# The first attention of a two-layer kernel: a third group of each tile summed by TensorE, and a tile's output copied from PSUM by VectorE

## The chip, the cores and the metric

The kernel runs on one core of a Trainium2 chip. The metric is the device time of one execution in microseconds. Engines are called TensorE (PE in the rows, PEld for its weight loads), VectorE (DVE), ScalarE (ACT), GpSimd (POOL) and SyncE (SP).

## The reference, as far as it matters here

Layer 0 normalizes an image of 256 channels and 64 x 64 places, forms q, k and v, and runs an attention of 8 heads over all S = 4096 places with d = 32. Layer 1 follows with another attention and an expert layer; the change doesn't touch them.

```python
q = _l2norm(q)
k = _l2norm(k)
attn = jnp.einsum('bhsd,bhtd->bhst', q, k) * temperature[None]
attn = jax.nn.softmax(attn, axis=-1)
out = jnp.einsum('bhst,bhtd->bhsd', attn, v)
```

## The kernel before

`attention_0` does this softmax attention for all heads. It is split into 16 runs (8 heads, two halves of the queries each), a run into 4 tiles of 512 queries, and a tile into 8 groups (`GROUPS`) of 512 keys. A group is two units of 256 keys. The order of every engine is written out by hand in one loop over runs and groups, and semaphores hold the engines together:

- **TensorE.** `scores` (L618) makes one unit of scores in two PSUM banks. There is a ring of three such pairs of banks (`RING_S`), so a unit waits until the exponential three places before it is done. `weighted` (L631) multiplies a group's exponentials with the values, into the tile's output bank, two groups later (`LAG`). `summed` (L643) adds up a group's exponentials with a matrix of ones, for the groups in `PE_SUMS`, into the tile's sum bank. Per group the order is: first unit, weighted product of the group two before, second unit, and the sum of that same earlier group if it has one.
- **ScalarE** turns each unit into exponentials (L520), in a ring of 4 groups in SBUF (`RING_P`), and copies a tile's finished output from PSUM to `outT` (L508, behind the third unit of the next tile).
- **VectorE** sums the other groups: the first of a tile into `acc` (L578), each further one by a pair of adds (L580 and L582). In front of group 7 it adds TensorE's sums to `acc` (`add_pe_sums`, L541), and at the end of the tile it adds the two halves of `acc` into `den` (L586).
- **The fold.** At group 8 of a run TensorE folds the last run's output and denominator (`fold_num`, `fold_den`, L649), and VectorE, in front of its group 7, transposes both (L551, L554), takes the reciprocal (L557) and multiplies (L561). Then GpSimd copies the quotient into the image, and after every second run loads the next head of its parity (L471, L472), six such loads in all behind the first two.

Two PSUM banks, 6 and 7, alternate between output and sums: a tile's sum bank is the one that holds the output of the tile before. So the first sum of a tile waits for the copy of the last tile's output (`o_copied`), and its first weighted product waits until `add_pe_sums` of the last tile has read the sums (`den_done`). ScalarE's exponentials of group g wait until the products (and sums) of group g - 4 are done (`pv_done`), and, where VectorE sums that group, for its add (`sum_done`).

Of the kernel before, what the change touches and what calls it, by code (L numbers as in the profile page):

```python
# [14 lines left out]
ACT = mybir.ActivationFunctionType  # L15
# [56 lines left out]
def build(nc, x, xT, wqkvT, wprojT, t_col, t_row, wq, wk, wv, bq, bk, bv, wg, bg, w1, b1, w2, b2, consts, out):  # L72
# [5 lines left out]
    with ExitStack() as ctx:  # L78
# [44 lines left out]
        def load_xT(sp):  # L123

            for n, s in enumerate(xT_loaded):
                sp.dma_start(tok[:, 8 * n:8 * n + 8, :], xT[8 * P * n:8 * P * (n + 1), :].rearrange("(t p) c -> p t c", p=P)).then_inc(s, 16)

        attention_0(nc, ctx, ps, big, cst, negt, qk_scr, x_slots, out, load_ahead, load_xT)
        norm_and_qkv_1(nc, ctx, ps, big, cst, eps, tok, wts, bvb, bcol, ahead_loaded, AHEAD, xT_loaded, q1_scr, tok_scr, k_parts, v_parts)
        w1_loaded, w2_loaded = ([ctx.enter_context(nc.semaphore(f"ffn_w{n}_loaded{b}")) for b in range(2)] for n in (1, 2))  # L130
# [221 lines left out]
def attention_0(nc, ctx, ps, big, cst, negt, qk_scr, x_slots, out, load_ahead, load_xT):  # L352
# [9 lines left out]
    TILES = ST // 2  # L362
    GROUPS = TT // 4
    NG = TILES * GROUPS
    NU = 2 * NG
    RUNS = 2 * HEADS
    RING_S, RING_P = 3, 4
    LAG = 2
    FOLD_AT = 8
    PE_SUMS = (1, 5)  # L370
    v0 = big[0].rearrange("p (t c) -> p t c", c=C)
    image = big[1].rearrange("p (f j c) -> p f j c", f=2, j=SUB)
    kst = [big[2][:, 2048 * b:2048 * b + 2048].bitcast(F16) for b in range(2)]
# [3 lines left out]
    outT = big[4][:, 2048:4096]  # L377
# [8 lines left out]
    def out_bank(t):  # L386
        return 6 + t % 2

    def sum_bank(t):
        return 7 - t % 2  # L390
# [6 lines left out]
    def by_pe(g):  # L397

        return g % GROUPS in PE_SUMS

# [10 lines left out]
    def place(u):  # L411
        return u if u < FOLD_PLACE else u + 1
# [12 lines left out]
    def runs(eng, body):  # L425


        for n in range(RUNS):
            body(n, n // 4, n // 2 % 2, n % 2)

    def sem(name):
        return ctx.enter_context(nc.semaphore(name))
# [3 lines left out]
    s_ready, exp_done, pv_done, sum_done = sem("s_ready"), sem("exp_done"), sem("pv_done"), sem("sum_done")  # L436
    sum_step, ones_ready = sem("sum_step"), sem("ones_ready")
    o_copied, den_done, acc_done = sem("o_copied"), sem("den_done"), sem("acc_done")
    num_folded, fold_done, image_done, rden_done = sem("num_folded"), sem("fold_done"), sem("image_done"), sem("rden_done")
    quot_done, turn_done = sem("quot_done"), sem("turn_done")  # L440

    with nc.Block() as block:
# [53 lines left out]
        @block.scalar  # L496
        def _(act):

            act.sem_inc(exp_done, RING_S)

            def copy_out(n, t):


                act.wait_ge(pv_done, n * NG + (RING_P + GROUPS * (t + 1)))
                if t == 0:

                    act.wait_ge(fold_done, n + 1)
                nc.scalar.activation(outT[:, 512 * t:512 * t + 512], ps[:, out_bank(t), :], ACT.Copy).then_inc(o_copied, 1)  # L508

            def run(n, hp, hb, half):  # L510
                act.wait_ge(vh_ready, hp * 4 + 2 * (hb + 1))
                for g in range(NG):

                    act.wait_ge(pv_done, n * NG + (g + 1))
                    if not by_pe(g):
                        act.wait_ge(sum_done, n * NDV + (3 + upto[g - RING_P]))
                    for u in (2 * g, 2 * g + 1):
                        act.wait_ge(s_ready, n * NU + (u + 1))
                        at = 2 * (place(u) % RING_S)
                        nc.scalar.activation(probs[:, g % RING_P, 2 * (u % 2):2 * (u % 2) + 2, :], ps[:, at:at + 2, :],  # L520
                                             ACT.Exp, bias=bound[hb]).then_inc(exp_done, 1)
                        if u % (2 * GROUPS) == 2 * (LAG - 1):
                            if g >= GROUPS:
                                copy_out(n, g // GROUPS - 1)
                            elif not isinstance(n, int) or n > 0:
                                copy_out(n - 1, TILES - 1)

            runs(act, run)
            copy_out(RUNS - 1, TILES - 1)

        @block.vector
        def _(dve):
            nc.vector.memset(ones, 1.0).then_inc(ones_ready, 1)
            dve.sem_inc(sum_done, 3)

            def add_pe_sums(n, t, ch):

                dve.wait_ge(pv_done, n * NG + (RING_P + GROUPS * t + PE_SUMS[-1] + 1))
                ch.wait()
                half = acc[:, 0:512]  # L540
                ch.step(nc.vector.scalar_tensor_tensor(out=half, in0=ps[:, sum_bank(t), :], scalar=1.0 / D, in1=half,  # L541
                                                       op0=ALU.mult, op1=ALU.add))
                ch.wait()
                dve.sem_inc(den_done, 1)

            def fold(n):


                dve.wait_ge(num_folded, n + 1)
                at = 2 * (FOLD_PLACE % RING_S)  # L550
                nc.vector.transpose(numT.rearrange("p (j d) -> p j d", d=D),  # L551
                                    ps[:, at, :].rearrange("p (c j) -> p j c", j=SUB)).then_inc(turn_done, 1)
                dve.wait_ge(fold_done, n + 2)
                nc.vector.transpose(denT.rearrange("p (j d) -> p j d", d=D),  # L554
                                    ps[:, at + 1, :].rearrange("p (c j) -> p j c", j=SUB)).then_inc(turn_done, 1)
                dve.wait_ge(turn_done, n * 2 + 3)
                nc.vector.reciprocal(rden, denT.rearrange("p (j d) -> p j d", d=D)[:, :, 0]).then_inc(rden_done, 1)  # L557
                dve.wait_ge(rden_done, n + 1)

                dve.wait_ge(image_done, n + 1)  # L560
                nc.vector.tensor_tensor(out=quot.rearrange("p (j d) -> p j d", d=D), in0=numT.rearrange("p (j d) -> p j d", d=D),  # L561
                                        in1=rden.unsqueeze(2).to_broadcast([P, SUB, D]), op=ALU.mult).then_inc(quot_done, 1)

            def run(n, hp, hb, half):
                first_run = isinstance(n, int) and n == 0
                ch = Chain(dve, sum_step, n * NDV)
                for t in range(TILES):
                    first = True
                    for g in range(GROUPS * t, GROUPS * (t + 1)):
                        if g % GROUPS == GROUPS - 1:  # L570
                            add_pe_sums(n, t, ch)
                        if g == FOLD_AT - 1 and not first_run:
                            fold(n - 1)
                        if not by_pe(g):
                            dve.wait_ge(exp_done, n * NU + (RING_S + 2 * g + 2))
                            a, b = probs[:, g % RING_P, 0:2, :], probs[:, g % RING_P, 2:4, :]
                            if first:
                                nc.vector.tensor_tensor(out=acc, in0=a, in1=b, op=ALU.add).then_inc(sum_done, 1)  # L578
                            else:
                                nc.vector.tensor_tensor(out=tmp[g % 2], in0=a, in1=b, op=ALU.add).then_inc(sum_done, 1)  # L580
                                dve.wait_ge(sum_done, n * NDV + (3 + upto[g]))
                                ch.link(nc.vector.tensor_tensor(out=acc, in0=acc, in1=tmp[g % 2], op=ALU.add))  # L582
                            first = False
                    if t == 0:
                        dve.wait_ge(fold_done, n + 1)
                    nc.vector.tensor_tensor(out=den[:, 512 * t:512 * t + 512], in0=acc[:, 0:512],  # L586
                                            in1=acc[:, 512:1024], op=ALU.add).then_inc(acc_done, 1)
                    dve.wait_ge(acc_done, n * TILES + (t + 1))

            runs(dve, run)  # L590
            fold(RUNS - 1)

        @block.tensor
        def _(pe):
# [42 lines left out]
            def summed(n, g):  # L637

                t, r = g // GROUPS, g % GROUPS
                if r == PE_SUMS[0]:  # L640
                    pe.wait_ge(o_copied, n * TILES + (t + 1))
                for j in range(4):
                    last = nc.tensor.matmul(ps[32 * j:32 * j + 32, sum_bank(t), :], ones, probs[:, g % RING_P, j, :],  # L643
                                            start=(r == PE_SUMS[0]), stop=(r == PE_SUMS[-1]), tile_position=(0, 32 * j))
                last.then_inc(pv_done, 1)
# [1334 lines left out]
```

## Time and profile before

| | |
|---|---|
| median of 3 runs | 2853.91 us (2853.75 to 2857.97) |
| profiled execution | 2856.51 us |
| its span, first to last instruction | 2854.7 us |
| mean granted TensorE clock | 0.985 of full speed |
| busy: TensorE, VectorE, ScalarE, GpSimd | 93%, 81%, 75%, 34% of the span |

The profile is of one execution. Busy time counts engine instructions; "idle before" is the time that an engine stood still in front of an instruction, and the name behind the arrow is what released it. In a timeline neighbouring instructions of one kind stand in one row, and x8 says how many; an f32 product of four column tiles appears as 8 matmuls. The chain of work that ended last is followed back only through the last stage, so what sets the time of the attention is read from its own stretch.

### The profile page before, as it was taken

What the parts mean: (1) busy time and instruction counts of PE and PEld (TensorE: products, weight loads), DVE (VectorE), ACT (ScalarE), POOL (GpSimd) and SP (SyncE); (2) the same over time, 40 slices, a digit from 0 to 9 for tenths busy, and PEclk for the clock granted to TensorE, in tenths of its full rate; (3) what the DMA queues carried; (4) which work ended last, traced back from release to release, by engine and by line L of the source; (5) the groups of instructions that cost most, each with busy time, mean ns of one, the idle gap of its engine ahead of it and who ended that gap; (6) DMA issues with size and microseconds to landing.
All of it is one profiled execution on the core that took longest, in us unless ns stands there. A gap on an engine that the chain in (4) does not pass through costs nothing. (4 is left out here: it accounts for less than half of the span.)

```text
span 2854.7 us, 68423 instructions
## 1 busy us (share of the span) xinstructions
PE 2664.2 (93%) x24258; PEld 1790.8 (63%) x24258; DVE 2322.4 (81%) x4777; ACT 2152.9 (75%) x3215; POOL 975.9 (34%) x890
## 2 busy tenths in 40 slices
PE   5879999999999999989899999999999969999998
PEld 2343333333333333336589898888888859999997
DVE  6939999998999999986577777777777757999997
ACT  1269999999999999972267776767777756777775
POOL 1300000000000000001135454444445457999987
PEclk9999999999999999999999999999999979999999
DMA  2279301010101030002100000000000017787775
GB/s 108 78 204 329 97 2 31 2 31 2 31 2 31 2 90 2 2 1 74 54 11 24 25 23 25 23 25 23 27 23 27 21 56 228 226 229 221 222 218 133
DMA packets 169627, 212.66 MB, mean 74 GB/s; under 512 B 15984, under 2 KB 153840, under 8 KB 167344
## 3 DMA queue, kind: packets, MB, share of 16 engines
q1 hardware_dynamic: 154944, 190.58, 22.0%
q0 software_dynamic: 14448, 19.14, 3.3%
q8 instruction: 124, 2.03, 0.3%
q14 instruction: 111, 0.91, 0.1%
HBM read 133.49 MB, written 76.19 MB: 73 GB/s over the span
## 5 line engine op out<-in xcount | busy, mean ns | idle before, releaser
L520 ACT ACTIVATE big<-ps,big 128x1024 f32<-128x1024 f32 x1024 | 1049.7, 1263 | 23.3 <-PE ps L618 20.5
L618 PE MATMUL ps<-big 128*32 128x512 f16 x8192 | 578.7, 381 | 59.8 <-ACT big L520 29.8
L618 PEld LDWEIGHTS ps<-big 128*32 128x32 f16 x8192 | 198.3, 96 | 601.7 <-ACT big L520 298.0
L631 PE MATMUL ps<-big 128*32 128x512 f32 x4096 | 528.6, 592 | 0.4 <-ACT big L520 0.4
L1090 POOL TENSOR_TENSOR w_parts<-extra,w_parts 128x512 fp32r<-128x512 f32 x256 | 329.9, 1293 | 437.5 <-ACT w_parts L1322 435.1
L580 DVE TENSOR_TENSOR big<-big 128x1024 f32<-128x1024 f32 x320 | 391.9, 1225 | 72.7 <-ACT big L520 60.5
L582 DVE TENSOR_TENSOR big<-big 128x1024 f32<-128x1024 f32 x320 | 396.4, 1239 | 11.0
L484 POOL COPY big<-big 128x512 f32 (+1 forms) x16 | 22.4, 1401 | 1073.0 <-DVE big L561 1073.0
L1734 POOL TENSOR_TENSOR e_parts<-big,e_parts 128x512 fp32r<-128x512 f32 x228 | 306.7, 1828 | 17.0 <-ACT e_parts L1827 17.0
L1155 PE MATMUL ps<-v_hi,w_parts 128*128 128x256 f32 x1024 | 305.9, 299 | 0.0
L1157 PE MATMUL ps<-v_hi,w_parts 128*128 128x256 f32 x1024 | 290.7, 284 | 0.0
L1156 PE MATMUL ps<-v_lo,w_parts 128*128 128x256 f32 x1024 | 290.6, 284 | 0.0
L1433 DVE MAX8 extra<-big 128x8 f32<-128x128 f32 x1024 | 216.8, 279 | 79.2 <-ACT big L1306 75.4
L1306 ACT ACTIVATE big<-ps 128x512 f32<-128x512 f32 x256 | 149.5, 596 | 116.2 <-PE ps L1157 81.2
L1321 ACT ACTIVATE extra<-ps 128x512 f32<-128x512 f32 x256 | 153.8, 601 | 104.2 <-PE ps L1193 93.7
L1833 ACT ACTIVATE ps<-ps,big 128x256 f32<-128x256 f32 x312 | 142.1, 456 | 117.1 <-PE ps L1767 117.1
L1155 PE MATMUL ps<-k_hi,q_parts 128*128 128x512 f32 x512 | 215.9, 422 | 7.6 <-POOL q_parts L1084 7.6
L1480 DVE SCALAR_TENSOR_TENSOR big<-big,extra 128x1024 f32<-128x1024 f32 x128 | 180.1, 1459 | 42.2 <-issue 42.2
L1157 PE MATMUL ps<-k_hi,q_parts 128*128 128x512 f32 x512 | 202.3, 395 | 0.0
L1156 PE MATMUL ps<-k_lo,q_parts 128*128 128x512 f32 x512 | 202.1, 395 | 0.0
L1156 PEld LDWEIGHTS ps<-v_lo,w_parts 128*128 128x128 f32 x1024 | 196.7, 192 | 2.5
L1155 PEld LDWEIGHTS ps<-v_hi,w_parts 128*128 128x128 f32 x1024 | 196.3, 192 | 2.4
(207 smaller groups left out, 5864.2 us busy)
## 6 DMA issues: line engine op xcount, KB each, us to landing
big<-w_in SPq DMA_DIRECT2D x78, 1024.0 KB, 7.5
x_slots<-big SPq DMA_DIRECT2D x34, 1040.0 KB, 12.3
big<-qk_scr SPq DMA_DIRECT2D x64, 256.0 KB, 6.4
big<-x_slots SPq DMA_DIRECT2D x39, 260.0 KB, 2.7
qk_scr<-big SPq DMA_DIRECT2D x64, 128.0 KB, 1.9
big<-b_in SPq DMA_DIRECT2D x39, 128.0 KB, 8.0
big<-x_in SPq DMA_DIRECT2D x8, 512.0 KB, 8.4
big<-xT_in SPq DMA_DIRECT2D x4, 1024.0 KB, 12.4
```

The costliest lines, as they stand in the source:

```text
L520: nc.scalar.activation(probs[:, g % RING_P, 2 * (u % 2):2 * (u % 2) + 2, :], ps[:, at:at + 2, :], ACT.Exp, bias=bound[hb]).then_inc(exp_do ...
L580: nc.vector.tensor_tensor(out=tmp[g % 2], in0=a, in1=b, op=ALU.add).then_inc(sum_done, 1)
L582: ch.link(nc.vector.tensor_tensor(out=acc, in0=acc, in1=tmp[g % 2], op=ALU.add))
L618: last = nc.tensor.matmul(ps[32 * j:32 * j + 32, at + a, :], kst[hb][:, P * k + 32 * j:P * k + 32 * j + 32], qst[hb][:, 2048 * half + 512 ...
L631: last = nc.tensor.matmul(ps[32 * j:32 * j + 32, out_bank(t), :], vh[hb][:, 4 * r + j, :], probs[:, g % RING_P, j, :], start=(r == 0), sto ...
L1090: nc.gpsimd.tensor_tensor(out=w_lo[c % RING_W], in0=wT[c % 2], in1=w_hi[c % RING_W].bitcast(F32), op=ALU.subtract).then_inc(lo_ready, 1)
L1155: nc.tensor.matmul(out, left_hi, right_hi, start=start, stop=False)
L1156: nc.tensor.matmul(out, left_hi, right_lo, start=False, stop=False)
L1157: return nc.tensor.matmul(out, left_lo, right_hi, start=False, stop=stop)
L1433: ins = nc.vector.max(pieces[:, 8 * g:8 * g + 8], score[:, PIECE * g:PIECE * g + PIECE])
L1480: nc.vector.scalar_tensor_tensor(out=work[b][:, cols], in0=score[:, cols], scalar=top[b][:, TOPK - 1:TOPK], in1=work[b][:, cols], op0=ALU. ...
L1734: nc.gpsimd.tensor_tensor(out=lo, in0=raw, in1=hi.bitcast(F32), op=ALU.subtract).then_inc(w_split, 1)
```

## The change

Three edits in `attention_0`:

- `PE_SUMS` becomes (1, 3, 5): TensorE sums group 3 of each tile too, and VectorE doesn't.
- `copy_out` moves from ScalarE to VectorE, as a `tensor_copy`, with the same waits. It is called in front of VectorE's group 1 of the next tile (behind the first add of that tile), and once after the last run.
- ScalarE's condition for waiting on VectorE's add asks for the group whose slot is reused, g - 4, and no longer for g. With (1, 5) both give the same answer.

```diff
-    PE_SUMS = (1, 5)
+    PE_SUMS = (1, 3, 5)
...
-                    if not by_pe(g):
+                    if not by_pe(g - RING_P):
                         act.wait_ge(sum_done, n * NDV + (3 + upto[g - RING_P]))
...
-                        if u % (2 * GROUPS) == 2 * (LAG - 1):
-                            if g >= GROUPS:
-                                copy_out(n, g // GROUPS - 1)
-                            elif not isinstance(n, int) or n > 0:
-                                copy_out(n - 1, TILES - 1)
 
             runs(act, run)
-            copy_out(RUNS - 1, TILES - 1)
...
+            def copy_out(n, t):
+
+                dve.wait_ge(pv_done, n * NG + (RING_P + GROUPS * (t + 1)))
+                if t == 0:
+                    dve.wait_ge(fold_done, n + 1)
+                nc.vector.tensor_copy(outT[:, 512 * t:512 * t + 512], ps[:, out_bank(t), :]).then_inc(o_copied, 1)
...
                     for g in range(GROUPS * t, GROUPS * (t + 1)):
+                        if g % GROUPS == 1:
+                            if t > 0:
+                                copy_out(n, t - 1)
+                            elif not first_run:
+                                copy_out(n - 1, TILES - 1)
                         if g % GROUPS == GROUPS - 1:
                             add_pe_sums(n, t, ch)
...
             runs(dve, run)
+            copy_out(RUNS - 1, TILES - 1)
             fold(RUNS - 1)
```

The function `copy_out` of ScalarE, with the same waits and an `activation` that copies, is removed.

## Rows read from the trace of the kernel before

**Rows 1.** The page's first line: the span.

```profile
span 2854.7 us, 68423 instructions
```

**Rows 2.** Groups by line, 176-1275 us: busy us, mean ns | idle before.

```profile
L520 ACT ACTIVATE big<-ps,big 128x1024 f32<-128x1024 f32 x1024 | 1049.7, 1263 | 23.3 <-PE ps L618 20.5
...
L541 DVE SCALAR_TENSOR_TENSOR big<-ps,big 128x512 f32<-128x512 f32 x64 | 44.3, 692 | 8.9 <-DVE big L582 0.5
```

**Rows 3.** Timeline of ScalarE, 580-680 us: start us, duration us.

```profile
588.63 0.59 ACT L508 ACTIVATE big<-ps 128x512 f32<-128x512 f32 x1
...
605.95 1.13 ACT L520 ACTIVATE big<-ps,big 128x1024 f32<-128x1024 f32 x1 [1.12 <-PE ps L618]
606.96 0.59 ACT L508 ACTIVATE big<-ps 128x512 f32<-128x512 f32 x1
...
623.38 0.74 ACT L508 ACTIVATE big<-ps 128x512 f32<-128x512 f32 x1
...
656.83 0.60 ACT L508 ACTIVATE big<-ps 128x512 f32<-128x512 f32 x1
```

**Rows 4.** Timeline of TensorE, 591-612 us.

```profile
592.01 1.03 PE L643 MATMUL ps<-big 128*32 128x512 f32 x8
592.87 0.60 PE L618 MATMUL ps<-big 128*32 128x512 f16 x8
...
597.61 1.33 PE L618 MATMUL ps<-big 128*32 128x512 f16 x16
...
605.22 0.61 PE L618 MATMUL ps<-big 128*32 128x512 f16 x8 [0.70 <-DVE big L554]
...
610.40 1.03 PE L643 MATMUL ps<-big 128*32 128x512 f32 x8
```

**Rows 5.** Timeline of VectorE, 635-645 us: a plain tile.

```profile
635.27 1.23 DVE L580 TENSOR_TENSOR big<-big 128x1024 f32<-128x1024 f32 x1 [0.58 <-ACT big L520]
...
641.99 1.23 DVE L578 TENSOR_TENSOR big<-big 128x1024 f32<-128x1024 f32 x1
```

**Rows 6.** Timeline of VectorE, 600-613 us: a tile with the fold.

```profile
600.38 1.23 DVE L580 TENSOR_TENSOR big<-big 128x1024 f32<-128x1024 f32 x1 [0.59 <-ACT big L520]
...
603.85 0.72 DVE L551 STREAM_TRANSPOSE big<-ps 128x512 f32<-128x512 f32 x1 [0.16 <-DVE big L541]
604.49 0.68 DVE L554 STREAM_TRANSPOSE big<-ps 128x512 f32<-128x512 f32 x1
...
608.90 1.53 DVE L586 TENSOR_TENSOR big<-big 128x512 f32<-128x512 f32 x1
610.46 1.22 DVE L578 TENSOR_TENSOR big<-big 128x1024 f32<-128x1024 f32 x1
611.61 1.22 DVE L580 TENSOR_TENSOR big<-big 128x1024 f32<-128x1024 f32 x1
```

**Rows 7.** Timeline of VectorE, 674-683 us: fold without head load.

```profile
677.46 0.69 DVE L586 TENSOR_TENSOR big<-big 128x512 f32<-128x512 f32 x1
678.18 1.23 DVE L578 TENSOR_TENSOR big<-big 128x1024 f32<-128x1024 f32 x1
```

**Rows 8.** Timeline of all engines, 1264-1275 us: the end.

```profile
1263.47 4.46 ACT L520 ACTIVATE big<-ps,big 128x1024 f32<-128x1024 f32 x4
...
1267.98 1.06 PE L631 MATMUL ps<-big 128*32 128x512 f32 x8 [0.39 <-ACT big L520]
...
1269.11 0.60 ACT L508 ACTIVATE big<-ps 128x512 f32<-128x512 f32 x1 [1.19 <-PE ps L631]
...
1272.75 1.07 PE L649 MATMUL ps<-big 128*32 128x512 f32 x8 [1.93 <-DVE big L586]
1273.89 0.72 DVE L554 STREAM_TRANSPOSE big<-ps 128x512 f32<-128x512 f32 x1 [0.44 <-PE ps L649]
```

**Rows 9.** Groups of VectorE over the whole span.

```profile
L1880 DVE CAST x_parts<-ps 128x512 fp32r<-128x512 f32 x39 | 26.6, 681 | 11.9 <-PE ps L1775 11.9
```

**Rows 10.** Timeline of TensorE, 176-186 us: the first sum.

```profile
184.46 1.03 PE L643 MATMUL ps<-big 128*32 128x512 f32 x8
```

More of the change, by code:

```diff
@@ L499, in _ @@
             act.sem_inc(exp_done, RING_S)
[L501 to L508, printed above, removed]
             def run(n, hp, hb, half):
```

## The prediction

> **What bounds the kernel now.** I read the page for the span, the groups by line of the first attention for its totals, the timelines of ScalarE, TensorE and VectorE over one of its runs for the order of work, and the timeline of its end for the delays between engines. The attention lies between about 176 and 1275 us of a span of 2854.7 us [rows 1]. Everything behind it is taken as only moved by what the attention loses or gains: the next stage needs its image, and no edited line runs there.
>
> In this stage ScalarE holds the pace: its 1,024 exponentials keep it busy for 1049.7 us, and it sat idle before them for 23.3 us in all [rows 2]. Two copies of tile 0 in neighbouring runs start at 588.63 and 656.83, so a run of four tiles takes 68.20 us. Within it the plain step between copies is 16.42 us, and the step in which the last run is folded is 18.33 us, with one idle of 1.12 us in front of an exponential [rows 3]. TensorE is close behind. Its order is fixed: a weighted product or a sum takes 0.86 us (592.01 to 592.87), and a score unit half of it, 0.43 (the five units and three products from 592.87 to 597.61 take 4.74) [rows 4]. A tile has 16 units, 8 products and 2 sums: 6.9 + 6.9 + 1.7 = 15.5 us, and two fold products per run make 63.8 of the 68.2 us.
>
> **The change, by each engine's own work.** A third sum per tile gives TensorE 0.86 us more: 16.4 us per tile. ScalarE loses its copy and has sixteen steps of about 1.0 us left, 16.0 us per tile. VectorE loses two 1.23 us adds per tile and gains one copy. So by work alone TensorE sets 16.4 us, 0.04 us less than a plain tile now. The waits decide otherwise.
>
> **The wait that the copy brings.** Sums of tile t go to the bank that holds the output of tile t-1, so the tile's first sum (group 3 of TensorE's order, L643) waits for that copy. Now ScalarE makes it early: at 588.63 for a sum that starts at 592.01, 2.8 us after the copy's end [rows 3, 4]. After the change VectorE makes it, behind everything that VectorE still owes tile t-1, and behind the first add of tile t. What VectorE owes starts with group 6 of t-1, which TensorE brings late. This makes a loop from one first sum to the next. I walk it with T = 0 at the start of a first sum.
>
> 1. First sum to the last score unit of group 6 (unit 13). Now 592.01 to 597.61 is 5.60 us [rows 4]; the new sum of group 3 stands between, + 0.86 = 6.46. The ring of three score banks doesn't hold unit 13: it needs exponential 10, done about 1.5 us earlier. ScalarE is free for it too: unit 12 comes 1.29 us before 13, its exponential takes a step of 1.0, so there are 0.3 us to spare.
> 2. Unit to exponential: the unit lasts 0.61 [rows 4], and ScalarE starts 0.07 after a product of TensorE ends (1267.98 + 1.06 to 1269.11) [rows 8]: 0.68. The stalled case, 605.22 to 605.95, has 0.73 [rows 3, 4].
> 3. The exponential: 1.13 [rows 3]. Hand-over to VectorE 0.05, as TensorE restarts 0.05 after ScalarE's work of 1263.47 + 4.46 ends [rows 8]. So VectorE's pair of adds for group 6 starts at 8.32; it has been idle since group 4.
> 4. VectorE's pair of group 6, the add of TensorE's sums (L541), the pair of group 7, the denominator (L586), up to the next tile's first add (L578): 635.27 to 641.99 = 6.72 [rows 5]. The sum of group 5 that L541 needs ends near 9.7, before L541 starts at 10.9, so it adds nothing.
> 5. First add to copy: 1.15, as 610.46 to 611.61, where nothing held the next add [rows 6].
> 6. The copy, unseen here. VectorE's cast of 512 columns out of PSUM takes 681 ns [rows 9], the add that reads the same bank 692 ns [rows 2], ScalarE's copy 0.59 [rows 3]: I take 0.68, the same engine and size, bounds 0.59 and 0.75. Hand-over to TensorE 0.05 (604.49 + 0.68 to 605.22) [rows 4, 6].
>
> Sum: 6.46 + 0.68 + 1.13 + 0.05 + 6.72 + 1.15 + 0.68 + 0.05 = **16.92 us** per tile. That is more than TensorE's 16.4 and ScalarE's 16.0, so it sets the tile: 0.5 us longer than a plain tile now, with TensorE idle 0.5 us in front of each first sum. Behind TensorE's waiting sum stand the score units of groups 4 and on; ScalarE waits for those, and VectorE for its exponentials, which closes the loop. What the removed VectorE adds give back lies before step 3, where VectorE is idle anyway. The ScalarE copy gives back nothing once ScalarE waits.
>
> The price of reading PSUM matters at step 6. The row has 681 ns for 512 fp32 columns [rows 9]. The Trainium skill (VectorE: DVE Perf Modes, "Why PSUM operands drop a tier") says that a PSUM operand holds an fp32 copy to one element a cycle; with its table's 120 + 512 cycles at 0.96 GHz that is an estimate of 0.66 us, which would make the whole change 1 us cheaper, and at the double rate of an SBUF copy the loop would be 0.27 us shorter, 17 us over the stage. The trace agrees with the single rate (0.68).
>
> **The tile with the fold.** In tile 0 of runs 1 to 15 the fold stands between L541 and the pair of group 7. VectorE's pair of group 6 starts at T = 8.32 as above. From there the trace gives 600.38 to 611.61 = 11.23 to the instruction behind the next first add [rows 6]; copy and hand-over 0.73; the next first sum starts at T = 20.28. That holds for the 6 runs in which GpSimd loads a head at that time; in the other 9 the denominator takes 0.72 instead of 1.56 (677.46 to 678.18 against 608.90 to 610.46) [rows 6, 7]: 19.44. TensorE alone would come sooner: the unit behind the fold can start at 8.32 + 4.11 + 0.73 = 13.16 (600.38 to 604.49, its 0.68, hand-over), and from such a unit to the first sum is 605.22 to 610.40 = 5.18 [rows 4]: 18.34. So here the wait for the copy is 1.1 to 1.9 us.
>
> **The end.** After the last tile's first sum VectorE reaches the denominator at 8.32 + 6.00 = 14.32 (6.72 less the denominator's own 0.72), copies from 15.04 to 15.72, then the numerator's fold starts at 15.77 and the denominator's 0.86 behind it, at 16.63. The last transpose starts 1.14 after that (1272.75 to 1273.89) [rows 8]: T = 17.77.
>
> **The sum.** The first sum of all stays at 184.46 [rows 10]. From there 63 steps: 48 plain x 16.92 = 812.2; folds 6 x 20.28 + 9 x 19.44 = 296.6. The last first sum is at 1293.2, the last transpose at 1311.0, against 1273.89 now: + 37 us. Per run: 3 x 16.92 + 19.44 = 70.2 (71.0 with a head load) for 68.2. The profiled execution took 2856.5 us with a span of 2854.7, the median of three runs is 2853.9; 2856.5 + 37 = 2893.5, and on the median **2891 us**, 1.3% slower.
>
> Bounds of the unseen. Copy 0.59 to 0.75: -0.09 to +0.07. First add to copy 1.15 to 1.28 (its 1.23 and a hand-over of 0.05, if it is held): +0.13. Unit to exponential up to 0.73: +0.05. Together the loop is 16.83 to 17.17, over 63 steps -6 to +16 us; another 0.1 us anywhere on the low side makes that -12. Own range of this case: 2879 to 2907.
>
> **The rivals.** *Faster: TensorE becomes the bound.* If the copy is done when the first sum is reached, the tile costs TensorE's 16.4 us and the fold tile about 18.3: 48 x 16.4 + 15 x 18.3 = 1062, + 17.8 behind it, the transpose at 1264, 10 us earlier: 2844. It decides if the loop is over 0.5 us shorter than my 16.92. For it: TensorE's and ScalarE's totals. Against it: nothing in the rows of steps 1 to 6 is 0.5 us too long. The Trainium skill (Perfetto Trace Analysis, "Engine Utilization") has it that in a well-optimized kernel at least one engine comes near full use; by that rule TensorE's total would set the time, which is this rival's 2844. The trace agrees for the kernel before, where ScalarE's exponentials alone take 1049.7 us of a stage of about 1095; it doesn't show whether it still holds once a loop goes through three engines.
>
> *No change.* The loop comes out at 16.5 to 16.6 us, which takes most of the mis-sizing of the rival above: 2849 to 2859.
>
> *Slower by more.* VectorE's copy holds the adds on either side of it (0.16 us each, the idle behind L541 [rows 6]), or exponentials of group 6 come late because ScalarE, starved and then hurried, uses up the 0.3 us of step 1. Both together, a loop of 17.4 us, are 63 x 0.48 = 30 us on top: 2921. Against it: the walk has those 0.3 us, and neighbouring adds without a hand-over run closer than that.
>
> **How the numbers follow.** Forecast 0.72; slower by more 0.11; TensorE the bound 0.12; no change 0.05. Predicted 2891. The range for 8 in 10 takes in the forecast's own and reaches half way into the neighbours on both sides: 2868 to 2915. A change is told from none at about 0.2% (6 us): faster 0.12, same 0.05, slower 0.83.
>
> **What would show it.** In the changed profile: first sums of L643's successor 16.9 us apart in plain tiles and 19.5 to 20.3 across a fold; TensorE idle 0.5 us in front of each, released by VectorE's copy, and over 1 us behind a fold; ScalarE idle in front of exponentials because of TensorE, in every tile and not once a run; VectorE idle before its pair of group 6; the copy at 0.68 us. Wrong would be: no idle of TensorE released by the copy (then the rival of 16.4 us holds), or first sums over 17.2 us apart.

## The result

| | before | after |
|---|---|---|
| median (of 4 runs each) | 2854.66 us | 2895.30 us (2895.16 to 2896.19) |
| ratio, 95% interval | | 1.0141 (1.0123 to 1.0158) |
| profiled execution, span | 2856.51, 2854.7 us | 2895.36, 2893.5 us |
| first sum of all to last transpose of all | 184.46 to 1273.89 | 184.33 to 1314.00 |

The kernel became 40.6 us slower; 37 were forecast. The times in the last row of the table are 1089.4 us apart before and 1129.7 us after: all of the loss lies in the first attention. Some 17 us of it lie in the 48 plain steps from one tile's first sum to the next, some 21 us in the 15 steps with a fold, and 2.4 us behind the last first sum, which starts at 1257.66 in the kernel before and at 1295.36 in the changed one. Line numbers have moved: L520 is now L511 (exponentials), L618 L616, L631 L629 and L643 L641, L649 L647 (TensorE), L541 L533, L551 L543, L578 L575, L580/L582 L577/L579, L586 L583, L554 L546, and the copy is L526.

The groups by line of the changed kernel, 176 to 1320 us (busy us, mean ns, idle before):

```profile
L511 ACT ACTIVATE big<-ps,big 128x1024 f32<-128x1024 f32 x1024 | 1069.8, 1119 | 57.4 <-PE ps L616 37.9 <-issue 0.2
...
L577 DVE TENSOR_TENSOR big<-big 128x1024 f32<-128x1024 f32 x256 | 313.0, 1223 | 236.5 <-ACT big L511 228.4 <-DVE big L533 8.1
...
L641 PE MATMUL ps<-big 128*32 128x512 f32 x1536 | 201.4, 596 | 38.3 <-DVE big L526 38.3
...
L526 DVE COPY big<-ps 128x512 f32<-128x512 f32 x64 | 43.7, 683 | 0.0
```

The copy takes 683 ns, and TensorE's sums now wait for it. VectorE's adds in front of which it waits stood like this in the kernel before (176 to 1275 us):

```profile
L580 DVE TENSOR_TENSOR big<-big 128x1024 f32<-128x1024 f32 x320 | 391.9, 1225 | 72.7 <-ACT big L520 60.5 <-DVE big L541 7.1
```

VectorE has 64 pairs of adds fewer and stands idle for 236.5 us in front of those that are left, for 72.7 before: the time that was taken off it is not used. ScalarE's idle rose from 23.3 [rows 2] to 57.4 us.

The timeline of TensorE, 604 to 632 us (two first sums, with a fold between them), answers to [rows 4]:

```profile
605.99 1.06 PE L641 MATMUL ps<-big 128*32 128x512 f32 x8 [0.39 <-DVE big L526]
...
612.46 1.05 PE L616 MATMUL ps<-big 128*32 128x512 f16 x16
...
626.29 1.06 PE L641 MATMUL ps<-big 128*32 128x512 f32 x8 [1.77 <-DVE big L526]
```

VectorE over the same tiles, 586 to 628 us, answers to [rows 5, 6]:

```profile
588.31 0.68 DVE L526 COPY big<-ps 128x512 f32<-128x512 f32 x1
...
597.40 1.23 DVE L577 TENSOR_TENSOR big<-big 128x1024 f32<-128x1024 f32 x1 [1.82 <-ACT big L511]
...
604.11 1.23 DVE L575 TENSOR_TENSOR big<-big 128x1024 f32<-128x1024 f32 x1
605.25 0.68 DVE L526 COPY big<-ps 128x512 f32<-128x512 f32 x1
605.85 1.22 DVE L577 TENSOR_TENSOR big<-big 128x1024 f32<-128x1024 f32 x1
...
614.34 1.23 DVE L577 TENSOR_TENSOR big<-big 128x1024 f32<-128x1024 f32 x1 [1.82 <-ACT big L511]
...
622.85 1.53 DVE L583 TENSOR_TENSOR big<-big 128x512 f32<-128x512 f32 x1
624.42 1.22 DVE L575 TENSOR_TENSOR big<-big 128x1024 f32<-128x1024 f32 x1
625.56 0.68 DVE L526 COPY big<-ps 128x512 f32<-128x512 f32 x1
```

Read as a loop: two copies are 605.25 - 588.31 = 16.94 us apart. From the first sum at 605.99 to unit 13 (the first of the 16 matmuls at 612.46) it is 6.47, from there to VectorE's pair of group 6 (614.34, after 1.82 us of idle) 1.88. One tile earlier that pair starts at 597.40, and from it to the first add are 6.71 us, to the copy 1.14, and from the copy to the sum 0.74: 6.47 + 1.88 + 6.71 + 1.14 + 0.74 = 16.94. Across the fold the first sums are 626.29 - 605.99 = 20.30 us apart. Over the whole attention 46 of the 48 plain steps are 16.94 to 16.96 (two are 17.29), and the 15 fold steps are 20.31 (6) or 19.47 (9). The idle of TensorE that the trace marks in front of a first sum is 0.39 us in nearly every plain tile, and 1.77 or 0.94 us behind a fold.

The end, 1300 to 1316 us, answers to [rows 8]:

```profile
1310.42 0.69 DVE L526 COPY big<-ps 128x512 f32<-128x512 f32 x1
...
1311.16 1.07 PE L647 MATMUL ps<-big,cst 128*32 128x512 f32 x8 [4.42 <-DVE big L526]
...
1312.05 1.90 PE L647 MATMUL ps<-big 128*32 128x512 f32 x8
...
1314.00 0.72 DVE L546 STREAM_TRANSPOSE big<-ps 128x512 f32<-128x512 f32 x1 [0.98 <-PE ps L647]
```

After 4.42 us of idle the second fold product runs for 1.90 us in place of 1.07: the view by windows gives a granted clock of 0.52 for 1312 to 1314 us, so nearly all of it at TensorE's lower level (1.2 of 2.4 GHz). That is 0.8 us which the sum did not have.

### The profile page after: what moved, and what is told of

It is laid out like the page before. It is cut to its first block and busy times, and to the rows that moved or that the text cites. A ratio compares the mean times of both kernels' runs of the same rounds, so it can differ in the third digit from the quotient of the medians.

```text
span 2893.5 us, 69255 instructions
## 1 busy us (share of the span) xinstructions
PE 2709.7 (94%) x24770; PEld 1847.0 (64%) x24770; DVE 2191.3 (76%) x4713; ACT 2156.4 (75%) x3151; POOL 975.8 (34%) x890
## 5 line engine op out<-in xcount | busy, mean ns | idle before, releaser
L511 ACT ACTIVATE big<-ps,big 128x1024 f32<-128x1024 f32 x1024 | 1069.8, 1119 | 57.4 <-PE ps L616 37.9
L616 PE MATMUL ps<-big 128*32 128x512 f16 x8192 | 574.7, 380 | 15.5 <-DMA big<-qk_scr 12.9
L616 PEld LDWEIGHTS ps<-big 128*32 128x32 f16 x8192 | 231.7, 97 | 526.7 <-issue 356.6
L629 PE MATMUL ps<-big 128*32 128x512 f32 x4096 | 532.4, 592 | 0.0
L577 DVE TENSOR_TENSOR big<-big 128x1024 f32<-128x1024 f32 x256 | 313.0, 1223 | 236.5 <-ACT big L511 228.4
L579 DVE TENSOR_TENSOR big<-big 128x1024 f32<-128x1024 f32 x256 | 318.0, 1242 | 8.8
L641 PE MATMUL ps<-big 128*32 128x512 f32 x1536 | 201.4, 596 | 38.3 <-DVE big L526 38.3
```

What stands on the lines that cost most here:

```text
L616: last = nc.tensor.matmul(ps[32 * j:32 * j + 32, at + a, :], kst[hb][:, P * k + 32 * j:P * k + 32 * j + 32], qst[hb][:, 2048 * half + 512 ...
L629: last = nc.tensor.matmul(ps[32 * j:32 * j + 32, out_bank(t), :], vh[hb][:, 4 * r + j, :], probs[:, g % RING_P, j, :], start=(r == 0), sto ...
```

## The experiments

Theory: the loop above sets the tile, so what counts is what stands between the exponentials of group 6 and the copy, and between the first sum and group 6. Rival: the work counts, TensorE's third sum or VectorE's copy. Of the times below, 2895.3 is the changed kernel's; each run stood beside runs of the kernel before (2855.1 to 2857.4 us).

**The same work, another order.** Two kernels keep all work of the changed kernel. One calls the copy in front of the first add of the next tile:

```diff
-                        if g % GROUPS == 1:
+                        if g % GROUPS == 0:
                             if t > 0:
                                 copy_out(n, t - 1)
```

> The changed kernel with copy_out one step earlier: in front of VectorE's first add of the next tile (group 0), not behind it. Nothing else moves and no work is taken away. Loop theory: the first add's 1.15 us leaves the loop, which becomes 15.8 us, shorter than TensorE's own 16.4; so plain steps of 16.4 us, fold steps 19.1 (6 with a head load) and 18.3 (9), in all 45 us less than changed: about 2850 us. Rival 'work, not order' (TensorE's added sum or VectorE's added copy is what costs): unchanged at 2895 us, as all work is still there.

Measured: 2851.6 us, ratio to before 0.9983 (0.9974 to 0.9993), so 43.7 us less than the changed kernel, with one instruction moved by one place. TensorE of that kernel, 707 to 745 us:

```profile
707.14 1.04 PE L641 MATMUL ps<-big 128*32 128x512 f32 x8
...
723.49 1.04 PE L641 MATMUL ps<-big 128*32 128x512 f32 x8
...
742.64 1.06 PE L641 MATMUL ps<-big 128*32 128x512 f32 x8 [0.64 <-DVE big L526]
```

The first sums of a plain tile are 16.35 us apart, TensorE's own work, with no wait. A fold step with a head load takes 19.15 and still waits 0.64 us for the copy.

The other puts the first sum one group later:

```diff
-    PE_SUMS = (1, 3, 5)
+    PE_SUMS = (2, 3, 5)
```

> The changed kernel with PE_SUMS = (2, 3, 5): the same three sums per tile on TensorE, the first one a group later (VectorE sums group 1 and not 2). Loop theory: first sum to the last unit of group 6 is 1.72 us shorter, so the loop is 15.2 us and TensorE's own 16.4 us sets the tile; fold steps 18.3 to 18.6: 48 us less than changed, about 2847 us, no or hardly any idle time in front of a first sum. Rival 'work, not order': unchanged at 2895 us.

Measured: 2859.5 us (1.0013, 1.0003 to 1.0023). The 36 us gained speak for the loop and against the rival, but 12 us more were expected: plain steps are 16.61 us, not 16.4. No sum of a plain tile waits for a copy, but once per tile two score units take 1.30 us where 1.04 is their due. The 0.26 us are read here as a wait for the ring of scores; the trace does not mark it. TensorE, 637 to 650 us:

```profile
642.79 1.03 PE L616 MATMUL ps<-big 128*32 128x512 f16 x16
644.51 1.30 PE L616 MATMUL ps<-big 128*32 128x512 f16 x16
```

The fold steps, 18.34 and 18.57, came out as expected.

**A dose.** The copy one place later, in front of group 3 (`if g % GROUPS == 3`):

> The changed kernel with copy_out one step later: in front of VectorE's group 3, so behind the pair of adds for group 2 too. Loop theory: the pair's 2.5 us and some 0.4 us of waiting for group 2's exponentials come into the loop of 16.94: plain steps 19.9 us, fold steps about 22.8 and 22.0, 3075 us in all; TensorE idle about 3.5 us in front of each first sum. Rival 'work, not order': 2895 us, as no work is added.

Measured: 3153.2 us (1.1034, 1.1012 to 1.1056). The steps that nothing else disturbs are 19.87 and the fold steps with a head load 22.83, both as expected, and the direction settles the rival. The 78 us beyond the expected 3075 are something else. TensorE, 700 to 747 us, and the windows (last columns: granted clock, DMA share, GB/s):

```profile
701.62 1.06 PE L641 MATMUL ps<-big 128*32 128x512 f32 x8 [3.32 <-DVE big L526]
...
724.44 1.93 PE L641 MATMUL ps<-big 128*32 128x512 f32 x8 [4.29 <-DVE big L526]
...
745.80 1.93 PE L641 MATMUL ps<-big 128*32 128x512 f32 x8 [3.33 <-DVE big L526]
```

```profile
724.50:727.50 3.00, 3.00 (x20) 0.87 (x24) 0.00 (x0) 0.15 (x1) 0.00 (x0) 0.50 0.01 3
705.00:715.00 10.00, 9.93 (x124) 3.58 (x120) 7.12 (x8) 8.99 (x9) 0.00 (x0) 1.00 0.04 9
```

After the idle of 4.29 us behind a fold TensorE starts at half its clock. The next three steps take 21.4, 22.6 and 21.6 us, and their sums start at half the clock too, though the idle in front of them is 3.3 us, as it was at 701.62. Over 200 to 1400 us the mean granted clock is 0.93, for 1.00 in the attention of the changed kernel. So the missing 78 us go with these slow stretches; no run was made that has the waits without them.

**The same useless work, in the loop and off it.** Two kernels give VectorE one more add of 128x512 per tile (except the very first), whose result nobody uses; the rest is the changed kernel. They differ only in its place: the second has `== 5` in the first line.

```diff
+                        if g % GROUPS == 1:
...
+                                ch.link(nc.vector.tensor_tensor(out=spare, in0=tmp[1][:, 0:512],
+                                                                in1=tmp[1][:, 512:1024], op=ALU.add))
```

> The changed kernel with one useless add of 128x512 on VectorE per tile (its result goes to a spare buffer), between the first add and the copy. It takes 0.69 us and its hand-over 0.16, as L533 does. Loop theory: 0.85 us more in every one of the 63 steps and once at the end, so plain steps 17.79 us, fold steps 20.3 and 21.2: 54 us more than changed, 2949 us. Rival 'VectorE's total work costs': the same as in the sister kernel, where the same add stands elsewhere.

> The same useless add on VectorE per tile, but in front of group 5, between the pairs of groups 4 and 6, where VectorE stood idle for 1.8 us. Loop theory: it is hidden whole, plain steps stay 16.94 us: 2895 to 2898 us. Rival 'VectorE's total work costs': the same time as the sister kernel, near 2949 if that is where that one lands.

Measured: 2947.6 us in the loop (1.0315, 1.0295 to 1.0336), 2897.95 off it (1.0142, 1.0121 to 1.0162). Against the changed kernel that is + 52 us and + 3 us for the same adds; by the ratios (1.0315 and 1.0142, for 1.0141) the second is nothing. VectorE in the first (700 to 722 us) and in the second (700 to 722 us); in both, L583 is the tile's first add, L568 the useless one, L527 the copy and L585 the first of a pair:

```profile
717.15 1.23 DVE L583 TENSOR_TENSOR big<-big 128x1024 f32<-128x1024 f32 x1
718.29 0.69 DVE L568 TENSOR_TENSOR big<-big 128x512 f32<-128x512 f32 x1
719.01 0.69 DVE L527 COPY big<-ps 128x512 f32<-128x512 f32 x1
```

```profile
719.56 0.69 DVE L568 TENSOR_TENSOR big<-big 128x512 f32<-128x512 f32 x1
721.34 1.23 DVE L585 TENSOR_TENSOR big<-big 128x1024 f32<-128x1024 f32 x1 [1.09 <-ACT big L512]
```

In the loop it stands straight in front of the copy and makes it 0.72 us later (plain steps 17.66), where 0.85 had been expected. Over 63 steps that is 45 us. Two plain steps of 19.35 us, in which the granted clock falls to 0.50 (351.5 to 354.5 and 942 to 945 us), add 3.4. So the total came out near the expected 54 in part by luck. Off the loop it only eats idle time: the pair of group 6 still waits for ScalarE, 1.09 us in place of 1.82.

**Each half of the change alone.** First the third sum, with the copy left on ScalarE (`PE_SUMS = (1, 3, 5)` and `by_pe(g - RING_P)`):

> Only the first half of the change: PE_SUMS = (1, 3, 5) and the wait for g - 4, while ScalarE keeps copy_out. Loop theory (the late copy on VectorE sets the tile at 16.94 us): the copy is early again, so the loop is gone; TensorE has 16.4 us of work a tile and ScalarE 16.0 + 0.5, so plain first sums come 16.4 to 16.6 us apart, fold steps about 18.3, and no first sum waits for a copy: 2843 to 2855 us. Rival 'the third sum itself costs' (0.86 us more of TensorE per tile, 64 x 0.86 = 55 us in part on the path): the time stays at 2885 or more.

Measured: 2865.8 us (1.0035, 1.0023 to 1.0048). The loop is gone, as are 29.5 of the 40.6 us, which speaks against the rival; but the theory's number missed by 11 us. Plain steps are 16.80 us. Its TensorE, 699 to 735 us:

```profile
714.70 0.61 PE L618 MATMUL ps<-big 128*32 128x512 f16 x8
715.58 0.61 PE L618 MATMUL ps<-big 128*32 128x512 f16 x8 [0.27 <-ACT big L520]
```

And its ScalarE, 690 to 730 us:

```profile
713.92 0.60 ACT L508 ACTIVATE big<-ps 128x512 f32<-128x512 f32 x1
714.40 16.43 ACT L520 ACTIVATE big<-ps,big 128x1024 f32<-128x1024 f32 x16
```

These two units should be 0.43 us apart and are 0.88: once per tile TensorE waits 0.45 us for an exponential. They are the second unit of group 2 and the first of group 3 of a tile (units 5 and 6), in a stretch where TensorE has no sums. Unit 6 needs the bank pair of unit 3, whose exponential starts at 714.40, right behind the 0.48 us that ScalarE spends on its copy. With the same order of TensorE and the copy on VectorE, early (the first experiment), steps are 16.35. So the 0.45 us are the copy's time on ScalarE: it is short of time in the groups without sums, and waits for TensorE in those with sums. The tile is not the larger of the two totals; the ring of three units is too short to even them out.

Then the copy on VectorE alone (`PE_SUMS = (1, 5)`):

> Only the second half: copy_out on VectorE in front of group 1, PE_SUMS stays (1, 5). Loop theory: the loop is one sum shorter, 16.94 - 0.86 = 16.1 us, about level with ScalarE's 16.0 and with VectorE's own work (5 pairs x 2.52 + first add, copy, L541 and denominator = 16.0), so plain steps of 16.1 to 16.3 us. VectorE is now full, the fold's 3.2 us on it come on top, so a run is 67.4 to 68.5 us for 68.2 before: 2838 to 2855 us. Rival 'the PSUM copy on VectorE costs by itself' (slower than on ScalarE, VectorE delayed by 0.7 us per tile): 2880 or more, plain steps near 16.9.

Measured: 2878.0 us (1.0079, 1.0063 to 1.0096), so the copy's move costs more than the sum. That is 23 us above the expected range and, by the time alone, nearer to the rival's 2880. Plain steps are 16.66 us. Its VectorE, 700 to 726 us:

```profile
704.87 0.68 DVE L526 COPY big<-ps 128x512 f32<-128x512 f32 x1
...
713.67 1.23 DVE L577 TENSOR_TENSOR big<-big 128x1024 f32<-128x1024 f32 x1 [0.69 <-ACT big L511]
...
721.52 0.68 DVE L526 COPY big<-ps 128x512 f32<-128x512 f32 x1
```

VectorE still waits in front of group 6, so it isn't full, and the first sums wait for the copy, those of plain tiles by 0.48 or 0.71 us. The loop has only found another way from the sum to group 6: TensorE's leg is 0.86 us shorter, but ScalarE then works off its backlog (unit 9's exponential 2.83 us behind the sum, then four of 1.0), which takes 6.83 us to exponential 13 where TensorE's way would have allowed it at 6.28. 6.83 + 1.13 + 0.05 + 6.72 + 1.15 + 0.68 + 0.05 = 16.61. That was worked out after the run; the two-sum kernel below, with the copy earlier and all its work kept, tests it against the rival.

**The copy earlier still, and better kernels.** The copy goes to the end of its own tile, ahead of the denominator:

```diff
+                    copy_out(n, t)
                     if t == 0:
                         dve.wait_ge(fold_done, n + 1)
                     nc.vector.tensor_tensor(out=den[:, 512 * t:512 * t + 512], in0=acc[:, 0:512],
```

With three sums:

> Three sums a tile, copy_out one step earlier than in the run with the copy in front of the first add: at the end of its own tile, in front of the denominator's add. Loop theory: plain steps are already TensorE's own 16.35 us and stay there; the 6 fold steps with a head load (19.16) fall to the 18.35 of the others, as their copy then ends before TensorE wants it: 5 us less, about 2846 us. Rival 'VectorE's position doesn't matter once the loop is below 16.4': equal to 2851.6.

Measured: 2846.1 us (0.9959, 0.9945 to 0.9973); plain steps 16.35, all fold steps 18.34 to 18.35, as expected.

With `PE_SUMS = (1, 5)`:

> PE_SUMS = (1, 5) with copy_out on VectorE in front of the denominator's add. The copy-alone run had plain steps of 16.66 us: the loop went through ScalarE, which works off its backlog between the first sum and group 6 (2.83 us to unit 9's exponential, four steps of 1.0, then the 9.78 us of exponential, hand-overs, VectorE's chain and the copy). Loop theory: with the first add and the denominator (1.88 us) out of it that loop is 14.8 us, and ScalarE's 16.0 and VectorE's own 16.2 set the plain steps: 16.0 to 16.2. VectorE is then full, with 3.2 to 4.4 us of fold per run on top: 2842 to 2862 us. Rival 'VectorE's copy costs by its work alone': stays at 2878.

Measured: 2834.2 us (0.9917, 0.9901 to 0.9934), 8 us below the expected range. With all of VectorE's work kept, the kernel is 44 us faster than with the copy alone, for a move of the copy by two places, and no first sum waits for its copy. So the rival is out, and the loop found there no longer sets the tile. ScalarE, 700 to 800 us, and VectorE, 745 to 800 us:

```profile
730.19 62.82 ACT L511 ACTIVATE big<-ps,big 128x1024 f32<-128x1024 f32 x62 [1.16 <-PE ps L611]
793.23 2.32 ACT L511 ACTIVATE big<-ps,big 128x1024 f32<-128x1024 f32 x2 [0.22 <-PE ps L611]
```

```profile
765.39 0.69 DVE L526 COPY big<-ps 128x512 f32<-128x512 f32 x1
...
781.39 0.69 DVE L526 COPY big<-ps 128x512 f32<-128x512 f32 x1
```

ScalarE has 62 exponentials in one piece, but VectorE doesn't stop either: its copies are 16.00 us apart, and between 200 and 1230 us its adds wait for exponentials by 1.9 us in all, for 215.4 us between 200 and 1270 in the changed kernel. So VectorE's own work is 16.0 us a tile, not 16.2. ScalarE and VectorE are both all but full here; which of them bounds this kernel was not tried.

Three sums in tile 0 of each run only, the tile in which VectorE also has the fold:

```diff
+    THREE = (0,)
...
-        return g % GROUPS in PE_SUMS
+        return g % GROUPS in (1, 5) or (g % GROUPS == 3 and g // GROUPS % TILES in THREE)
```

> As the two-sum kernel with the copy in front of the denominator, but tile 0 of each run, where the fold comes on top of VectorE, has three sums and the others two. Work per run: TensorE 64.7 us, ScalarE 64.3, VectorE 65.4 (66.6 with a head load). If order no longer costs anything, a run takes about 66.5 us for 68.2 before and 67.4 with three sums everywhere: about 2828 us (2820 to 2840). If the ring of three score units keeps TensorE's and ScalarE's uneven groups from evening out, it stays at 2845 or more.

Measured: 2831.3 us (0.9911, 0.9895 to 0.9928), a run of four tiles in 66.48 us. This is the fastest of all, though 3 us ahead of two sums everywhere is within what these few runs scatter (2829.6 to 2835.3). The same with tile 1 too:

> As the kernel with three sums in tile 0 alone (2831.3 us), with three sums in tile 1 too, so that VectorE catches up sooner after the fold, at 0.86 us more of TensorE per run. The run of 66.48 us there was set by ScalarE's 64 steps (63.7) and its idle around the fold. If VectorE's backlog after the fold plays a part in that, it gets faster by up to 0.4 us a run: 2825. If TensorE's uneven groups cost (the tile of three sums takes 16.35 where one of two sums takes 15.94), it gets slower by 0.4 us a run: 2838.

Measured: 2838.9 us (0.9933, 0.9916 to 0.9950): the slower of the two outcomes.

## Why the prediction was right

- **What bounds the kernel before.** ScalarE in front, TensorE close behind: borne out in that taking the copy off ScalarE pays (2834.2 us) once it is early on VectorE. One reading was off: 16.42 us is only one of the plain steps. From the next copy, at 623.38, to that at 656.83 [rows 3] are two steps of 33.45 us together, so a plain tile before takes 16.6 us on average, and the changed one is 0.3 us longer, not 0.5. The forecast time was added up from the first sum on and did not use it.
- **Work alone would give 16.4 us a tile.** Shown by the kernel with the copy in front of the first add: 16.35.
- **The loop.** 16.92 us forecast, 16.94 measured; its parts 6.46 (6.47), 1.86 (1.88), 6.72 (6.71), 1.15 (1.14), 0.73 (0.74). Shown to be the cause by the moved copy (- 43.7 us), the dose, and the pair of useless adds (+ 52 and + 3 us). TensorE's marked idle in front of a plain tile's first sum is 0.39 us, where 0.5 was expected. Two plain steps of 17.29 lie beyond the 17.2 that was named as a sign against it; what stretches them was not looked into.
- **The unseen price.** The copy was set at 0.68 from the cast [rows 9] and took 0.683. The Trainium skill's rule (VectorE: DVE Perf Modes, "Why PSUM operands drop a tier") that a PSUM operand leaves an fp32 copy one element a cycle is borne out. The estimate of 0.66 us from the table on the same page of the Trainium skill ("The TRN2 errata", 120 + 512 cycles at 0.96 GHz) would have been some 1.5 us off over the stage.
- **The fold step.** 20.28 and 19.44 forecast, 20.31 and 19.47 measured. TensorE's marked idle is 1.77 us in front of the one shown, and 0.94 us, a little under the 1 us expected, in the nine without a head load.
- **The sum.** 37 us against 40.6. The last first sum is at 1295.36, forecast at 1293.2: 0.02 to 0.03 us too little in each of 63 steps, and two steps with 0.35 us extra, of which the kernel before has one too. Behind it 0.8 us came from the clock in the last fold product, a term that the walk of the end lacked.
- **What was expected of ScalarE** was wrong in one point. It was to stand idle in front of exponentials in every tile; the timeline shows 35 exponentials in one piece of 37.0 us, and its marked gaps, up to 1.65 us, only around folds. What it loses in plain tiles is spread in parts too small to be marked.
- **The rivals.** "TensorE becomes the bound" (2844) is what the three-sum kernel with the copy in front of the denominator shows (2846.1). The 0.3 us of room for ScalarE in step 1 turned out to matter, not in the changed kernel but in that with the copy alone, where ScalarE's way became the longer one.

What stays open: why the kernel with sums in groups 2, 3 and 5 loses 0.26 us a tile at its ring is read from one timeline and not tried by a run of its own; and what sets the 66.48 us of the fastest kernel's run was not taken apart beyond ScalarE's 64 steps and the fold.

## What to carry to other kernels

Before work is moved to the engine with the lowest load, look for where its result is awaited, and walk from there once around through all engines back to the same place: where the sum of that way is longer than every engine's own work, it is the time of a tile. In an in-order queue the place of an instruction can matter more than its engine: one place earlier was worth 44 us here, one place later cost 258, of which some 78 go with TensorE's lower clock. And totals per tile only tell the time if the rings between two engines are long enough to even out a tile's heavy and light groups; here they hold three units, and up to 0.45 us per tile hung on it.

## What the runs showed of the hardware

TensorE's clock: with the copy late by a pair of adds, TensorE idles 3.3 to 3.5 us in front of 57 first sums and 4.29 us in front of six. The six of 4.29 us all start at the lower level (1.93 us for 8 matmuls, granted clock 0.50 from 724.5 to 727.5 us). Of the 57, 22 run at full clock (1.06 us), and the others wholly or in part at the lower level. So the length of the last idle alone doesn't tell the level here. The end of the changed kernel says the same: behind 4.42 us of idle the first 8 matmuls take 1.07 us, and only the next 8 take 1.90.

VectorE lets an instruction that waits for nothing start before the last one ends: the copy starts 1.14 us behind the start of a 1.23 us add (604.11 to 605.25), and the next add 0.60 us behind the start of a copy of 0.68 (605.25 to 605.85). So the useless add of 0.69 us with its own wait cost the copy only 0.72 us, and not the 0.85 expected from [rows 6], where the instruction behind the wait used the result.
